# Ratio attention: value products in batches of eight key tiles, a ring of sixteen for the weights, and denominators placed between the numerators

## The chip, the cores and the metric

The kernel runs on one core of a Trainium2 chip. The metric is the device time of one execution in microseconds (us). Five engines of the core work beside each other, each through its own instructions in order, and wait for each other on semaphores: PE (matrix products), DVE (elementwise, also from PSUM), ACT (activation functions), POOL (elementwise, not from PSUM) and SP (which here issues the transfers).

## The reference, cut to what matters

A block of an attention and two layers behind it; the change touches only the first attention, over 4096 tokens with 16 heads of 16 channels, whose weights are a ratio of two products instead of a softmax:

```python
q = jax.nn.elu(q) + 1
k = jax.nn.elu(k) + 1
rot_q, rot_k = apply_rope(q), apply_rope(k)
attn_num = jnp.einsum('bhid,bhjd->bhij', rot_q, rot_k)
attn_denom = jnp.einsum('bhid,bhjd->bhij', q, k)
attn_weights = attn_num / attn_denom
out = jnp.einsum('bhij,bhjd->bhid', attn_weights, v)
```

Behind it come two layers of a windowed attention with a gated MLP, all in float32.

## The kernel before, in words

`ratio_attention` works through 128 bodies: 16 heads times 8 chunks of 512 queries (`BODIES = H * NC`). In a body the 4096 keys go by in 32 key tiles of 128 keys; two key tiles are a unit, four are a quad. So a body has 32 tiles, 16 units, 8 quads. What happens to each tile:

- PE makes the denominators of a unit (`den`, L543: two bf16 products of 96 rows and 512 columns into `ps_d`, which holds two units) and the numerator of one tile (`num`, L566: one such product into `ps_n`, which holds three tiles, `NRING = 3`). Query and key stand there as bf16 parts, six 16-row groups beneath each other.
- ACT takes the reciprocal square root of a unit's denominators out of `ps_d` into the ring `y` of eight units (L616); POOL squares it in place (L525) for eleven units of sixteen, ACT itself (L625) for the five in `ACT_SQ = (2, 5, 8, 11, 14)`. The result is one over the denominator.
- DVE multiplies numerator and `y` into the ring `wt` (L654, one instruction per tile; `WRING = 8` tiles of f32).
- PE multiplies `wt` with the values (`values`, L550): per quad four f32 products with 32 columns of weights, one for each group of 32 rows of `ps_o`, so that they stand side by side in the array. The trace records each as two instructions, so a quad is eight. They accumulate over the body; then DVE copies `ps_o` out (`copy_out`, L641) and SP stores it.

The order is written out by hand. PE goes in order: for each quad `num, den, num, den, num`, then `values` of the quad before, then the fourth `num`. The denominators run four units ahead (`AHEAD = 4`). Three waits on PE matter. A numerator waits until DVE has emptied its bank of the three, which is the tile three before; at the start of a body the banks do not line up (32 is no multiple of 3), so that tiles 0 and 1 take the banks of tiles 30 and 31 of the body before (`bank_before`):

```python
def num(tile):
    pe.wait_ge(w_ready, n * TILES + (bank_before(tile) + 1 + W0))
```

A denominator of unit u + 4 waits for the reciprocal square root of unit u + 2, which had the same half of `ps_d`:

```python
pe.wait_ge(rsqrt_done, n * UNITS + (u + AHEAD - 1 + RS0))
```

And `values` of a quad waits for that quad's four tiles of `wt`; the second one of a body also for the copy of `ps_o`. On the other engines: a reciprocal square root waits for its denominators and for the slot of `y`, eight units back; DVE waits for the numerator, for the square of the unit, and at every fourth tile for the value products that last read the slots of `wt`; the copy stands on DVE after the fourth tile of a body (`COPY_AT`). At the first body of every pair of heads POOL stages the pair's values into `v_pair` (L534) after square `STAGE_AT`, in two pieces.

Of the kernel before, what the change touches and what calls it, by code (L numbers as in the profile page):

```python
# [27 lines left out]
TILES = NB  # L28
UNITS = TILES // 2
YRING = 8  # L30
WRING = 8
NRING = 3
AHEAD = 4
STAGE_AT = 4
STAGE_CUT = 8
GROUPS = 4
QUADS = TILES // GROUPS
UNROLL = 2
COPY_AT = GROUPS
ACT_SQ = (2, 5, 8, 11, 14)  # L40
POOL_SQ = tuple(u for u in range(UNITS) if u not in ACT_SQ)

# [388 lines left out]
def ratio_attention(nc, a, v_all, parts, groups_out):  # L431
# [3 lines left out]
    with ExitStack() as t:  # L435
        def sb(name, shape, dt=F32):
            return t.enter_context(nc.sbuf_tensor(name, shape, dt))

        def sem(name):
            return t.enter_context(nc.semaphore(name))  # L440
# [5 lines left out]
        y = sb("y", [P, YRING, 2, CH])  # L446
        wt = sb("wt", [P, WRING, CH])
        v_pair = sb("v_pair", [P, NB, 2 * E])
# [9 lines left out]
        w_ready, av_done = sem("w_ready"), sem("av_done")  # L458
        out_copied, v_staged, out_stored = sem("out_copied"), sem("v_staged"), sem("out_stored")
# [4 lines left out]
        RS0, W0, AV0, STORED0 = 2, 2 * YRING, 1, 16 * GROUPS + ONE  # L464
        PAIR = 2 * NC

        def bank_before(tile):

            if tile >= NRING:
                return tile - NRING  # L470
            return max(x for x in range(TILES) if x % NRING == tile) - TILES

        def sq_wait(eng, n, u):
            if u in POOL_SQ:
                eng.wait_ge(sq_pool, n * len(POOL_SQ) + POOL_SQ.index(u) + 1)
            else:
                eng.wait_ge(sq_act, n * len(ACT_SQ) + ACT_SQ.index(u) + 1)
# [39 lines left out]
        @block.gpsimd  # L517
        def _(pool):
            nc.gpsimd.memset(wt[:], 0.0).then_inc(cleared, 1)
            nc.gpsimd.memset(v_pair[:], 0.0).then_inc(cleared, 1)  # L520

            def square(n, u):
                r = u % YRING
                pool.wait_ge(rsqrt_done, n * UNITS + (u + 1 + RS0))
                nc.gpsimd.tensor_tensor(y[:, r], y[:, r], y[:, r], ALU.mult).then_inc(sq_pool, 1)  # L525

            with pool.Fori(0, H // 2) as h2:
                for u in POOL_SQ:
                    square(h2 * PAIR, u)
                    if u == STAGE_AT:  # L530

                        pool.wait_ge(av_done, h2 * (PAIR * QUADS) + (1 + AV0))
                        for lo, hi in ((0, STAGE_CUT), (STAGE_CUT, NB)):
                            nc.gpsimd.tensor_copy(v_pair[:, lo:hi], v_all[:, lo:hi, ds(h2 * (2 * E), 2 * E)]).then_inc(v_staged, 1)  # L534
                with pool.Fori(1, PAIR) as n2:
                    for u in POOL_SQ:
                        square(h2 * PAIR + n2, u)

        @block.tensor
        def _(pe):  # L540
            def den(k_at, q_at, u):
                for j in (0, 1):
                    mm = nc.tensor.matmul(ps_d[:, u % 2, j, :], kf[:, ds(k_at + (2 * u + j) * P, P)], qf[:, ds(q_at, CH)],  # L543
                                          start=True, stop=True)
                mm.then_inc(den_done, 1)

            def values(quad):
                for g in range(GROUPS):
                    tile = quad * GROUPS + g
                    mm = nc.tensor.matmul(ps_o[32 * g:32 * g + 32, :], v_pair[:, tile, :], wt[:, tile % WRING, :],  # L550
                                          start=(quad == 0), stop=(quad == QUADS - 1))
                mm.then_inc(av_done, 1)

            pe.wait_ge(cleared, 2)
            pe.wait_ge(head_loaded, 16 * LOADS)

            for g in range(GROUPS):
                nc.tensor.matmul(ps_o[32 * g:32 * g + 32, :], v_pair[:, 0, :], wt[:, 0, :], start=True, stop=False)
            for u in range(AHEAD):
                if u >= 2:  # L560
                    pe.wait_ge(rsqrt_done, u - 1 + RS0)
                den(0, 0, u)
            def body(n, k_at, q_at, k_nx, q_nx, pair_index, next_head):
                def num(tile):
                    pe.wait_ge(w_ready, n * TILES + (bank_before(tile) + 1 + W0))
                    nc.tensor.matmul(ps_n[:, tile % NRING, :],  # L566
                                     kr[:, ds(k_at + tile * P, P)], qr[:, ds(q_at, CH)],
                                     start=True, stop=True).then_inc(num_done, 1)

                def den_ahead(u):  # L570
                    if next_head is not None and u + AHEAD == UNITS:
                        pe.wait_ge(head_loaded, next_head * (16 * LOADS) + 16 * LOADS)
                    pe.wait_ge(rsqrt_done, n * UNITS + (u + AHEAD - 1 + RS0))
                    if u + AHEAD < UNITS:
                        den(k_at, q_at, u + AHEAD)
                    else:
                        den(k_nx, q_nx, u + AHEAD - UNITS)

                for quad in range(QUADS):
                    num(quad * GROUPS)  # L580
                    den_ahead(2 * quad)
                    num(quad * GROUPS + 1)
                    den_ahead(2 * quad + 1)
                    num(quad * GROUPS + 2)

                    pe.wait_ge(w_ready, n * TILES + (quad * GROUPS + W0))
                    if quad == 1:
                        if pair_index is not None:
                            pe.wait_ge(v_staged, pair_index * 2 + 1)
                        pe.wait_ge(out_copied, n + 1)  # L590
                    if quad == 1 + STAGE_CUT // GROUPS and pair_index is not None:
                        pe.wait_ge(v_staged, pair_index * 2 + 2)
                    values((quad - 1) % QUADS)
                    num(quad * GROUPS + 3)

            with pe.Fori(0, BODIES // UNROLL) as m:
                at = pe.snap(m * UNROLL)
                nxt = pe.snap(at + UNROLL)
                for b in range(UNROLL):
                    here, there = at + b, (nxt if b == UNROLL - 1 else at + (b + 1))  # L600
                    body(here, pe.snap((here % PAIR) // NC * N), pe.snap(here % PAIR * CH),
                         pe.snap((there % PAIR) // NC * N), pe.snap(there % PAIR * CH),
                         here // PAIR if b == 0 else None, there // NC if b == UNROLL - 1 else None)
            pe.wait_ge(w_ready, BODIES * TILES + W0)
            values(QUADS - 1)

        @block.scalar
        def _(act):
# [21 lines left out]
        @block.vector  # L630
        def _(dve):
            dve.wait_ge(cleared, 1)
            dve.sem_inc(w_ready, W0)
            dve.sem_inc(av_done, AV0)
            dve.sem_inc(out_stored, STORED0)

            def copy_out(n):

                dve.wait_ge(av_done, n * QUADS + (1 + AV0))
                dve.wait_ge(out_stored, n * (16 * GROUPS) + ONE)  # L640
                nc.vector.tensor_copy(osb[:], ps_o[:]).then_inc(out_copied, 1)  # L641

            with dve.Fori(0, BODIES) as n:
                for tile in range(TILES):
                    u, quad = tile // 2, tile // GROUPS
                    if tile == COPY_AT:
                        copy_out(n)
                    dve.wait_ge(num_done, n * TILES + (tile + 1))
                    if tile % 2 == 0:
                        sq_wait(dve, n, u)  # L650
                    if tile % GROUPS == 0:

                        dve.wait_ge(av_done, n * QUADS + (quad + AV0))
                    nc.vector.tensor_tensor(wt[:, tile % WRING, :], ps_n[:, tile % NRING, :],  # L654
                                            y[:, u % YRING, tile % 2, :], ALU.mult).then_inc(w_ready, 1)
            copy_out(BODIES)
# [857 lines left out]
```

## Time and profile before

| | us |
|---|---|
| median of 3 runs | 5364.03 (5362.37 to 5370.12) |
| the profiled execution | 5366.66 |
| its span, first to last instruction | 5364.9 |
| busy PE, DVE, ACT, POOL | 4850.6, 4057.5, 3494.6, 3050.0 |

The span is what the profiler saw between the first and the last instruction, 1.8 us less than the same execution's time. Busy time is the sum of an engine's occupied time, in which overlapping instructions count once. Matrix products follow each other into the array before the one ahead has ended, so the start of the next one, not the duration, tells how long one holds the engine.

### The profile page before, as it was taken

To read this page: it belongs to the slowest core of one execution; us is meant where nothing else is said; L and a number is where in the kernel's file an instruction comes from. 1 tells how busy PE (TensorE), PEld (TensorE's weight loads), DVE (VectorE), ACT (ScalarE), POOL (GpSimd) and SP (SyncE) were. 2 spreads that over 40 slices of the span, in tenths; PEclk is the share of its full clock that TensorE was granted. 3 is DMA by queue.
4 is the path that set the end of the run, shared out by engine and by line. 5 is a ranking of instruction groups with operands and counts; after the bars stand their busy time and mean duration, and the time that the engine had idled before them with its cause. 6 is when DMAs were issued, how large, how long until landed. Compare 5 with 4: busy or idle time off the path is not lost. (4 is left out here: it accounts for less than half of the span.)

```text
span 5364.9 us, 98756 instructions
## 1 busy us (share of the span) xinstructions
PE 4850.6 (90%) x24816; PEld 2007.4 (37%) x24816; DVE 4057.5 (76%) x6006; ACT 3494.6 (65%) x4565; POOL 3050.0 (57%) x1898
## 2 busy tenths in 40 slices
PE   6769999999999999999999996688888988888798
PEld 3313333333333333333333332355554435555444
DVE  4758888888888888888888886677774237777523
ACT  3558888888888888888888884344443224444322
POOL 1368898998998988999989894112121002122100
PEclk9879999999999999999999998888888998888899
DMA  3441121021202210220222002200000000000000
GB/s 102 145 73 20 16 29 29 5 29 29 29 6 29 28 22 14 29 29 6 28 29 29 6 6 99 69 3 3 4 3 16 0 21 3 3 3 3 17 0 31
DMA packets 104983, 140.74 MB, mean 26 GB/s; under 512 B 41900, under 2 KB 78336, under 8 KB 98816
## 3 DMA queue, kind: packets, MB, share of 16 engines
q1 hardware_dynamic: 104960, 140.47, 12.8%
q8 instruction: 10, 0.16, 0.0%
q14 instruction: 13, 0.11, 0.0%
HBM read 94.26 MB, written 46.14 MB: 26 GB/s over the span
## 5 line engine op out<-in xcount | busy, mean ns | idle before, releaser
L654 DVE TENSOR_TENSOR wt<-ps_n,y 128x512 f32<-128x512 f32 x4096 | 2566.0, 684 | 364.4 <-PE ps_n L566 361.7
L525 POOL TENSOR_TENSOR y<-y 128x1024 f32<-128x1024 f32 x1408 | 2640.7, 1893 | 324.6 <-ACT y L616 319.8
L616 ACT ACTIVATE y<-ps_d 128x1024 f32<-128x1024 f32 x2048 | 1989.4, 1020 | 376.2 <-DVE wt L654 216.8
L566 PE MATMUL ps_n<-qr,kr 96*128 x4096 | 1408.8, 382 | 15.4 <-DVE wt L654 12.9
L543 PE MATMUL ps_d<-qf,kf 96*128 (+1 forms) x4104 | 1224.6, 380 | 0.3 <-ACT y L616 0.3
L550 PE MATMUL ps_o<-wt,v_pair 128*32 128x512 f32 x8200 | 1092.9, 605 | 0.8 <-DVE wt L654 0.8
L566 PEld LDWEIGHTS ps_n<-qr,kr 96*128 x4096 | 335.5, 97 | 1189.2 <-issue 939.5
L625 ACT ACTIVATE y<-y 128x1024 f32<-128x1024 f32 x640 | 677.2, 1058 | 8.2
L948 POOL TENSOR_TENSOR wa_u<-wa_u,wa_vs 128x256 f32<-128x256 f32 x66 | 48.2, 731 | 1050.9 <-DVE wa_vs L1116 1050.9
L543 PEld LDWEIGHTS ps_d<-qf,kf 96*128 (+1 forms) x4104 | 399.3, 97 | 456.2 <-issue 13.7
L1076 ACT ACTIVATE wa_pr<-wa_sm,wa_nmx 128x256 f32<-128x256 f32 x512 | 253.8, 497 | 449.5 <-DVE wa_nmx L1152 449.5
L973 PE MATMUL wa_ps_p<-w_qkv_l,wa_hst 128*128 128x512 f32 x792 | 380.8, 618 | 11.7 <-POOL wa_hst L938 11.7
L999 PE MATMUL wa_ps_t<-ident,wa_pr 128*128 128x128 f32 x1024 | 177.3, 329 | 231.4 <-DVE wa_pr L1158 231.4
L1362 DVE SCALAR_TENSOR_TENSOR mlp_hm<-mlp_ps_a,b,mlp_ge 128x512 f32<-128x512 f32 x96 | 72.0, 750 | 340.2 <-PE mlp_ps_a L1265 333.0
L1327 ACT ACTIVATE mlp_ge<-mlp_ps_g,b 128x512 f32<-128x512 f32 x96 | 65.9, 686 | 387.5 <-PE mlp_ps_g L1265 387.5
L550 PEld LDWEIGHTS ps_o<-wt,v_pair 128*32 128x32 f32 x8200 | 161.3, 108 | 414.8 <-DVE wt L654 269.0
L999 PEld LDWEIGHTS wa_ps_t<-ident,wa_pr 128*128 128x128 f32 x1024 | 140.1, 169 | 299.4 <-DVE wa_pr L1158 299.4
L1081 ACT ACTIVATE wa_pT<-wa_ps_t 128x1024 f32<-128x1024 f32 x128 | 131.0, 1024 | 139.6 <-PE wa_ps_t L999 139.6
L1009 PE MATMUL wa_ps_ov<-wa_pT,wa_vv 128*64 128x128 f32 x2048 | 221.6, 403 | 0.1
L973 PEld LDWEIGHTS wa_ps_p<-w_qkv_l,wa_hst 128*128 128x128 f32 x792 | 142.1, 192 | 187.5 <-issue 177.6
L1009 PEld LDWEIGHTS wa_ps_ov<-wa_pT,wa_vv 128*64 128x64 f32 x2048 | 201.0, 211 | 18.3 <-issue 17.8
L1229 POOL COPY mlp_hs<-f 128x512 f32 x16 | 9.8, 613 | 325.7 <-DVE mlp_cen L1343 299.6
(142 smaller groups left out, 4302.7 us busy)
## 6 DMA issues: line engine op xcount, KB each, us to landing
qk_part<-p SPq DMA_DIRECT2D x24, 1024.0 KB, 4.5
value_groups<-osb SPq DMA_DIRECT2D x512, 32.0 KB, 1.6
og<-value_groups SPq DMA_DIRECT2D x32, 512.0 KB, 7.4
qf<-qk_part SPq DMA_DIRECT2D x96, 128.0 KB, 4.5
kf<-qk_part SPq DMA_DIRECT2D x96, 128.0 KB, 7.7
qr<-qk_part SPq DMA_DIRECT2D x96, 128.0 KB, 10.9
kr<-qk_part SPq DMA_DIRECT2D x96, 128.0 KB, 14.2
w_qkv_l<-in_L_ffn_wqkv SPq DMA_DIRECT2D x3, 1536.0 KB, 6.9
```

The costliest lines, as they stand in the source:

```text
L525: nc.gpsimd.tensor_tensor(y[:, r], y[:, r], y[:, r], ALU.mult).then_inc(sq_pool, 1)
L543: mm = nc.tensor.matmul(ps_d[:, u % 2, j, :], kf[:, ds(k_at + (2 * u + j) * P, P)], qf[:, ds(q_at, CH)], start=True, stop=True)
L550: mm = nc.tensor.matmul(ps_o[32 * g:32 * g + 32, :], v_pair[:, tile, :], wt[:, tile % WRING, :], start=(quad == 0), stop=(quad == QUADS - 1))
L566: nc.tensor.matmul(ps_n[:, tile % NRING, :], kr[:, ds(k_at + tile * P, P)], qr[:, ds(q_at, CH)], start=True, stop=True).then_inc(num_done, 1)
L616: nc.scalar.activation(y[:, u % YRING], ps_d[:, u % 2], ACT.Abs_reciprocal_sqrt).then_inc(rsqrt_done, 1)
L625: nc.scalar.activation(y[:, q % YRING], y[:, q % YRING], ACT.Square).then_inc(sq_act, 1)
L654: nc.vector.tensor_tensor(wt[:, tile % WRING, :], ps_n[:, tile % NRING, :], y[:, u % YRING, tile % 2, :], ALU.mult).then_inc(w_ready, 1)
L973: mm = nc.tensor.matmul(ps_p[:, n, :], hst[:, par, k, :], w[:, k, n * INNER:(n + 1) * INNER], start=(k == 0), stop=(k == DH - 1))
L999: mm = nc.tensor.transpose(ps_t[:, hh // 2, ((hh % 2) * 2 + slot) * P:((hh % 2) * 2 + slot + 1) * P], pr[:, g, hh, slot * P:(slot + 1) * P ...
L1009: mm = nc.tensor.matmul(ps_o[FD * r:FD * r + FD, x, :], vv[:, slot, (2 * x + r) * FD:(2 * x + r + 1) * FD], pT[:, g, r * 2 + xx, slot, :], ...
L1076: nc.scalar.activation(pr[:, g, hh, :], sm[:, g, hh, :], ACT.Exp, bias=nmx[:, g, hh:hh + 1], accum_out=den[:, g, hh:hh + 1]).then_inc(s["e ...
L1081: nc.scalar.activation(pT[:, g].rearrange("p h s n -> p (h s n)"), ps_t[:].rearrange("p a n -> p (a n)"), ACT.Copy)\
```

## The change

Eight tiles make a batch (`BATCH`), and a body has four. The value products of a whole batch, eight, follow each other without anything between. `wt` has sixteen slots. DVE waits for the value products at every eighth tile, and the copy stands after the eighth tile. Of the eight numerators and four denominators of a batch, PE's order is `num, den, num, num, den, num, den, num, den, num, num`, then the value products of the batch before, then the eighth `num`. POOL stages `v_pair` after the seventh square instead of the fifth (`STAGE_AT`), and PE waits for both pieces at once. The number of instructions on each engine that compute something is the same.

```diff
-WRING = 8
+WRING = 16
-STAGE_AT = 4
+STAGE_AT = 6
-QUADS = TILES // GROUPS
+BATCH = 2 * GROUPS
+BATCHES = TILES // BATCH
-COPY_AT = GROUPS
+COPY_AT = BATCH
...
-                for quad in range(QUADS):
-                    num(quad * GROUPS)
-                    den_ahead(2 * quad)
-                    num(quad * GROUPS + 1)
-                    den_ahead(2 * quad + 1)
-                    num(quad * GROUPS + 2)
-
-                    pe.wait_ge(w_ready, n * TILES + (quad * GROUPS + W0))
...
-                    values((quad - 1) % QUADS)
-                    num(quad * GROUPS + 3)
+                for batch in range(BATCHES):
+                    tile, unit = batch * BATCH, batch * (BATCH // 2)
+                    num(tile)
+                    den_ahead(unit)
+                    num(tile + 1)
+                    num(tile + 2)
+                    den_ahead(unit + 1)
+                    num(tile + 3)
+                    den_ahead(unit + 2)
+                    num(tile + 4)
+                    den_ahead(unit + 3)
+                    num(tile + 5)
+                    num(tile + 6)
+
+                    pe.wait_ge(w_ready, n * TILES + (tile + W0))
+                    if batch == 1:
...
+                        pe.wait_ge(out_copied, n + 1)
+                    values((batch - 1) % BATCHES)
+                    num(tile + 7)
```

On PE, in the loop over bodies, from the last denominators of a quad (L543) over a numerator (L566) to a body's second value products (L550) and the numerator behind them, before (ISA and REGISTER_ALU rows hold the waits):

```order
L543 ISA [waits rsqrt_done]
L543 MATMUL ps_d<-qf,kf 128x512
...
L566 ISA [waits w_ready]
L566 MATMUL ps_n<-qr,kr 128x512
L589 ISA [waits w_ready]
L590 REGISTER_ALU [waits v_staged]
L550 MATMUL ps_o<-wt,v_pair 32x512 [waits out_copied]
L550 MATMUL ps_o<-wt,v_pair 32x512 x3
L565 REGISTER_ALU
L566 ISA [waits w_ready]
L566 MATMUL ps_n<-qr,kr 128x512
```

And the same place now, from the last denominators of a batch (L544) over two numerators (L567) to the value products (L551):

```order
L544 ISA [waits rsqrt_done]
L544 MATMUL ps_d<-qf,kf 128x512
...
L567 REGISTER_ALU [waits w_ready]
L567 MATMUL ps_n<-qr,kr 128x512
L566 REGISTER_ALU
L567 REGISTER_ALU [waits w_ready]
L567 MATMUL ps_n<-qr,kr 128x512
L597 ISA [waits w_ready]
L598 REGISTER_ALU [waits v_staged]
L551 MATMUL ps_o<-wt,v_pair 32x512 [waits out_copied]
L551 MATMUL ps_o<-wt,v_pair 32x512 x7
```

A run of value products has eight members instead of four; two numerators instead of one stand between it and the denominators ahead, and no denominator stands in it.

On DVE, at the start of the loop over bodies, the products into `wt` (L654) around the copy of `ps_o` (L641), before:

```order
L654 TENSOR_TENSOR wt<-ps_n,y 128x512 [waits sq_pool]
L648 REGISTER_ALU
L654 TENSOR_TENSOR wt<-ps_n,y 128x512 [waits num_done]
L639 REGISTER_ALU
L640 ISA [waits av_done]
L641 COPY osb<-ps_o 128x512 [waits out_stored]
L648 REGISTER_ALU
L477 ISA [waits num_done]
L654 TENSOR_TENSOR wt<-ps_n,y 128x512 [waits av_done,sq_act]
```

And now (L660 the products, L647 the copy):

```order
L660 TENSOR_TENSOR wt<-ps_n,y 128x512 [waits sq_pool]
L654 REGISTER_ALU
L660 TENSOR_TENSOR wt<-ps_n,y 128x512 [waits num_done]
L645 REGISTER_ALU
L646 ISA [waits av_done]
L647 COPY osb<-ps_o 128x512 [waits out_stored]
L654 REGISTER_ALU
L476 ISA [waits num_done]
L660 TENSOR_TENSOR wt<-ps_n,y 128x512 [waits av_done,sq_pool]
```

The copy moved from behind the fourth to behind the eighth product of a body, still right behind the first numerator that follows the value products.

## Rows read from the trace of the kernel before

**Rows 1.** The page: slices of the span, PE, DVE and granted clock.

```profile
PE   6769999999999999999999996688888988888798
DVE  4758888888888888888888886677774237777523
PEclk9879999999999999999999998888888998888899
```

**Rows 2.** Busy time in the stretch of the 128 bodies, by engine in the header's order.

```profile
core 0: us, PE busy (x) PEld busy (x) DVE busy (x) ACT busy (x) POOL busy (x), PEclk, DMA share, GB/s
328.00:3281.00 2953.00, 2935.49 (x16393) 895.26 (x16391) 2632.48 (x4225) 2589.30 (x2686) 2647.82 (x1424) 1.00 0.15 22
```

**Rows 3.** The page's groups: out<-in, count | busy, mean ns | idle before, releaser.

```profile
L654 DVE TENSOR_TENSOR wt<-ps_n,y 128x512 f32<-128x512 f32 x4096 | 2566.0, 684 | 364.4 <-PE ps_n L566 361.7
L525 POOL TENSOR_TENSOR y<-y 128x1024 f32<-128x1024 f32 x1408 | 2640.7, 1893 | 324.6 <-ACT y L616 319.8
L616 ACT ACTIVATE y<-ps_d 128x1024 f32<-128x1024 f32 x2048 | 1989.4, 1020 | 376.2 <-DVE wt L654 216.8
L566 PE MATMUL ps_n<-qr,kr 96*128 x4096 | 1408.8, 382 | 15.4 <-DVE wt L654 12.9
```

**Rows 4.** Timeline of PE, quads in the middle: start us, length, what, count.

```profile
2022.83 0.61 PE L566 MATMUL ps_n<-qr,kr 96*128 x2
2023.28 0.59 PE L543 MATMUL ps_d<-qf,kf 96*128 x2
2024.36 0.38 PE L566 MATMUL ps_n<-qr,kr 96*128 x1
2024.66 1.06 PE L550 MATMUL ps_o<-wt,v_pair 128*32 128x512 f32 x8
2025.66 0.61 PE L566 MATMUL ps_n<-qr,kr 96*128 x2
```

**Rows 5.** Timeline at 2010 to 2013 us, PE's second half of a quad's value products first.

```profile
2010.14 1.06 PE L550 MATMUL ps_o<-wt,v_pair 128*32 128x512 f32 x8
...
2010.59 0.61 PE L550 MATMUL ps_o<-wt,v_pair 128*32 128x512 f32 x4
2011.14 0.61 PE L566 MATMUL ps_n<-qr,kr 96*128 x2
2011.56 1.97 DVE L654 TENSOR_TENSOR wt<-ps_n,y 128x512 f32<-128x512 f32 x3 [0.34 <-PE ps_n L566]
2012.38 0.38 PE L566 MATMUL ps_n<-qr,kr 96*128 x1 [0.20 <-DVE wt L654]
```

**Rows 6.** Timeline of DVE over one body, from copy to copy.

```profile
2014.78 0.69 DVE L654 TENSOR_TENSOR wt<-ps_n,y 128x512 f32<-128x512 f32 x1 [0.54 <-PE ps_n L566]
2015.38 0.68 DVE L641 COPY osb<-ps_o 128x512 f32<-128x512 f32 x1
...
2020.43 2.48 DVE L654 TENSOR_TENSOR wt<-ps_n,y 128x512 f32<-128x512 f32 x4 [0.18 <-PE ps_n L566]
2023.26 2.48 DVE L654 TENSOR_TENSOR wt<-ps_n,y 128x512 f32<-128x512 f32 x4 [0.34 <-PE ps_n L566]
...
2038.41 0.68 DVE L641 COPY osb<-ps_o 128x512 f32<-128x512 f32 x1
```

**Rows 7.** Timeline: ACT behind a unit's denominators, and PE's weight loads beside value products.

```profile
2016.18 0.16 PEld L550 LDWEIGHTS ps_o<-wt,v_pair 128*32 128x32 f32 x8 [0.42 <-DVE osb L641]
2017.62 0.59 PE L543 MATMUL ps_d<-qf,kf 96*128 x2
2018.33 1.02 ACT L616 ACTIVATE y<-ps_d 128x1024 f32<-128x1024 f32 x1 [0.89 <-PE ps_d L543]
```

**Rows 8.** Timeline at the first body: PE's denominators behind ACT, and the first numerator.

```profile
322.25 1.93 PE L558 MATMUL ps_o<-wt,v_pair 128*32 128x512 f32 x8 [48.96 <-DMA kr<-qk_part]
325.26 1.94 ACT L616 ACTIVATE y<-ps_d 128x1024 f32<-128x1024 f32 x2 [28.38 <-PE ps_d L543]
326.34 1.95 PE L543 MATMUL ps_d<-qf,kf 96*128 96x512 bf16 x4 [0.34 <-ACT y L616]
328.08 0.63 PE L566 MATMUL ps_n<-qr,kr 96*128 x1
```

**Rows 9.** POOL's clearing of the ring, and the staging of a pair's values.

```profile
L519 POOL MEMSET wt<- 128x4096 f32 x1 | 3.5, 3511 | 5.3 <-POOLq L176 5.3
...
1808.25 1.16 POOL L534 COPY v_pair<-v_all 128x256 f32 x2
```

More of the change, by code:

```diff
@@ L530, in _ @@
                     if u == STAGE_AT:
-                        pool.wait_ge(av_done, h2 * (PAIR * QUADS) + (1 + AV0))
+                        pool.wait_ge(av_done, h2 * (PAIR * BATCHES) + (1 + AV0))
                         for lo, hi in ((0, STAGE_CUT), (STAGE_CUT, NB)):
@@ L545, in den, with values @@
                 mm.then_inc(den_done, 1)
-            def values(quad):
-                for g in range(GROUPS):
-                    tile = quad * GROUPS + g
+            def values(batch):
+                for at in range(BATCH):
+                    tile, g = batch * BATCH + at, at % GROUPS
                     mm = nc.tensor.matmul(ps_o[32 * g:32 * g + 32, :], v_pair[:, tile, :], wt[:, tile % WRING, :],
-                                          start=(quad == 0), stop=(quad == QUADS - 1))
+                                          start=(tile < GROUPS), stop=(tile >= TILES - GROUPS))
                 mm.then_inc(av_done, 1)
@@ L577, in den_ahead @@
                         den(k_nx, q_nx, u + AHEAD - UNITS)
-                for quad in range(QUADS):
-                    num(quad * GROUPS)
-                    den_ahead(2 * quad)
-                    num(quad * GROUPS + 1)
-                    den_ahead(2 * quad + 1)
-                    num(quad * GROUPS + 2)
-                    pe.wait_ge(w_ready, n * TILES + (quad * GROUPS + W0))
-                    if quad == 1:
+                for batch in range(BATCHES):
[13 more added lines that the diff above has]
+                    if batch == 1:
                         if pair_index is not None:
-                            pe.wait_ge(v_staged, pair_index * 2 + 1)
+                            pe.wait_ge(v_staged, pair_index * 2 + 2)
                         pe.wait_ge(out_copied, n + 1)
-                    if quad == 1 + STAGE_CUT // GROUPS and pair_index is not None:
-                        pe.wait_ge(v_staged, pair_index * 2 + 2)
-                    values((quad - 1) % QUADS)
-                    num(quad * GROUPS + 3)
+                    values((batch - 1) % BATCHES)
+                    num(tile + 7)
             with pe.Fori(0, BODIES // UNROLL) as m:
@@ L604, in _ @@
             pe.wait_ge(w_ready, BODIES * TILES + W0)
-            values(QUADS - 1)
+            values(BATCHES - 1)
         @block.scalar
@@ L637, in copy_out @@
             def copy_out(n):
-                dve.wait_ge(av_done, n * QUADS + (1 + AV0))
+                dve.wait_ge(av_done, n * BATCHES + (1 + AV0))
                 dve.wait_ge(out_stored, n * (16 * GROUPS) + ONE)
@@ L644, in _ @@
                 for tile in range(TILES):
-                    u, quad = tile // 2, tile // GROUPS
+                    u, batch = tile // 2, tile // BATCH
                     if tile == COPY_AT:
@@ L650, in _ @@
                         sq_wait(dve, n, u)
-                    if tile % GROUPS == 0:
-                        dve.wait_ge(av_done, n * QUADS + (quad + AV0))
+                    if tile % BATCH == 0:
+                        dve.wait_ge(av_done, n * BATCHES + (batch + AV0))
                     nc.vector.tensor_tensor(wt[:, tile % WRING, :], ps_n[:, tile % NRING, :],
```

## The prediction

> **What bounds the kernel now.** I read the page's slices first [rows 1]. From the fourth to the 25th of 40 slices PE stands at 9 with the granted clock at 9 too; that is the stretch of the 128 bodies, 2953 us of the 5364.9 us span, at a granted clock of 1.00, and PE is busy in 2935 us of it, DVE in 2632, ACT in 2589 and POOL in 2648 [rows 2]. So PE is the engine without slack there, and the others have 10 to 12% each. The groups say the same from the other side [rows 3]: DVE's idle time before its products is almost all for a numerator of PE (361.7 of 364.4 us), while PE's numerators waited 12.9 us in all for DVE.
>
> Then the timeline of a quad. From one numerator behind the value products to the next, 2022.83 to 2025.66, a quad takes 2.83 us on PE [rows 4]. Seven bf16 products later (2022.83 to 2024.36, 0.22 us each) the last numerator ahead of the value products starts; the value products start 0.30 us behind it, their second half 0.45 us later, and the next numerator 0.55 us behind that [rows 4, 5]. So an excursion into value products holds the numerators up for 1.30 us. DVE does its four products in 2.48 us and idles 0.34 us per quad [rows 6]: 0.69 us for one that starts fresh, 0.60 us for each that follows ((2.48 - 0.69) / 3). A body takes 23.03 us, from copy to copy [rows 6], which is eight quads (22.64) and 0.39 us at its start, where the numerator of tile 1 waits for DVE's product of tile 31 [rows 5].
>
> **What the change saves on PE.** Per batch one excursion goes. The two halves of the second quad join the first excursion, at 0.45 us a half if they follow as the second half follows the first, or 0.43 us if part of the 0.45 is the first half's start (an estimate: two spacings of a bf16 product, 2 x 0.217). I take 0.44. An excursion of eight then holds numerators up for 0.30 + 0.45 + 2 x 0.44 + 0.55 = 2.18 us. By PE's own work a batch would be 15 spacings and this, 3.30 + 2.18 = 5.48 us, against 2 x 2.83 = 5.66.
>
> **What is late next.** While PE is in the value products nobody fills `ps_n`, which holds three tiles. With the last numerator of a batch's seven issued, DVE has at most three products in hand, 3 x 0.60 = 1.80 us; the next numerator is 2.18 us away and DVE starts 0.43 us behind a numerator's start (2011.14 to 2011.56 [rows 5], 2022.83 to 2023.26 [rows 4, 6]). Before, four products were done in 2.83 us with idling to spare; now DVE runs dry in every batch, and PE cannot work ahead to make up for it, as the numerators need the banks and the denominators the two halves of `ps_d`. So I follow one batch as a chain. Time 0 is the start of the numerator behind the value products, tile 7; the batch that follows has tiles 8 to 15:
>
> - DVE starts on tile 7 at 0.43 and ends at 1.12. Tile 10 has its bank and starts 0.13 us after that (DVE's end is 2011.56 + 0.69 = 2012.25, the numerator stands at 2012.38 [rows 5]): 1.25, where PE alone would have been at 1.10.
> - The batch's second denominator pair follows, its second product at 1.25 + 2 x 0.22 = 1.69. ACT starts 0.49 us behind such a product (2017.62 + 0.22 to 2018.33 [rows 7]): 2.18, and takes 1.02 us [rows 3]: 3.20.
> - The fourth denominator pair needs that half of `ps_d`. PE follows ACT by 0.06 us (325.26 + 1.02 to 326.34 [rows 8]): 3.26, where PE had been free at about 2.9. Between them PE only had the third pair, which waits in the same way for the first.
> - Tiles 13 and 14: 3.26 + 2 x 0.22 = 3.70 and 3.92. The bank of tile 14 is free when DVE has done tile 11: 0.43 + 4 x 0.60 + 0.69 + 0.13 = 3.65, earlier, so ACT decides and not the bank.
> - The value products and the next numerator: 3.92 + 2.18 = 6.10 us.
>
> So a batch takes 6.10 us, where two quads took 5.66. Two of a body's four batches are worse. At the body's start tile 1 instead of tile 2 waits for the numerator behind the value products, with one more product behind the wait: 6.32. In the batch where the copy stands between tiles 7 and 8, DVE is 0.60 us late for all that follows: tile 11 starts at 1.63 + 0.69 + 0.13 = 2.45, and tile 14 waits for the bank until 3.43 + 0.69 + 0.13 = 4.25, that is 6.43. A body is then 2 x 6.10 + 6.32 + 6.43 = 24.95 us, 1.92 more than 23.03, and 128 bodies give **246 us**. With 0.43 or 0.45 for a half it is 10 us less or more.
>
> **What costs nothing.** The ring of sixteen is cleared on POOL by a memset twice as long, 3.5 us more [rows 9], in a stretch where PE waits 49 us for the first keys [rows 8]. The wait for a whole batch of `wt` is met long before: tile 7 is done at 1.12, the value products start at 4.2. DVE's wait for slots looks two batches back. POOL's eleven squares, 11 x 1.89 = 20.8 us, fit into 24.95 as they did into 23.03. The staging of `v_pair` comes eight times, 1.16 us each [rows 9], and is wanted a batch after it may start; should PE stand for it and for a square ahead of it, it is 8 x (1.16 + 1.89) = 24 us, below it is nothing, and I take nothing. Eight value products instead of four behind the last body add 0.9 us. All that is outside the 128 bodies stays.
>
> The sum is made against the profiled execution: 5366.7 + 246 + 0.9 = 5613.6 us. That execution stands 2.6 us above the median of the runs, so I say 5611.
>
> **The rivals.** *Only the bank binds.* If ACT answers sooner than the chain has it, tile 14 starts at 3.65 and a batch is 5.83 (5.85 at the body's start, 6.43 with the copy): 23.94 a body, 0.91 more, 116 us: 5480. For it: ACT is idle 376 us in all. Against: the links 0.49, 1.02 and 0.06 are each a row of their own.
>
> *The second four value products do not join.* If they cost what an excursion of their own costs, the eight hold the numerators up for 2 x 1.30 - 0.22 = 2.38 us, 0.20 more than I have, in 512 batches 102 us more: 5713. For it: no row shows more than two halves in a row. Against: the eight loads of a quad's value products are recorded within 0.16 us [rows 7], so that those of the second half lie under the first half's products, and the next ones could too. The Trainium skill ("TensorE: Matmul & The Clock Gate", "The mechanism") says that a weight load overlaps running products only where the row group is another one; all of these products use all rows, so by that rule each half would wait for its load and this rival would hold. The trace disagrees for the one step ahead that it shows, and a third and fourth half no run here has.
>
> *PE's saving arrives, and it gets faster.* The place is the same excursion: if DVE's supply bridges it, a batch is 5.48 us, a body 4 x 5.48 + 0.39 = 22.31, 0.72 less, and the time is 5366.7 - 92 = 5275 us. It decides from the point where the products in hand last longer than 2.18 + 0.43 = 2.61 us, which takes five banks at 0.60 us; there are three. The Trainium skill ("TensorEngine Tiling (Array Packing)", "Key Properties") says that a change of tiling mode drains TensorE. The trace agrees: 0.30 and 0.55 us on either side of the value products instead of 0.22 and 0.45. By this rule alone halving the excursions must pay, and it speaks for this rival.
>
> *Gain and loss cancel.* If the halves that join passed at 0.20 us each instead of 0.44, the eight of a body would give back 8 x 0.24 = 1.92 us, all that the chain costs: 5364. Nothing in the rows has a half at that pace.
>
> **How the numbers follow.** The forecast has a chance of 0.63, with a range of its own from 5580 to 5650 (0.06 us a batch either way, 31 us, and part of the staging above). Only the bank: 0.13. Not joined: 0.12. Slower than that by something unseen, such as a lower clock from PE's new gaps: 0.05. Faster: 0.05. Cancelled: 0.02. The range from 5475 to 5715 holds the forecast and the two rivals beside it, all but their outer halves. A difference of 0.2%, 11 us, is about what a measurement of this kernel can tell from no change (its three runs lie within 8 us). Slower by over 0.2% is 0.93, within 0.02, faster 0.05.
>
> **What would show it.** In the new profile the timeline of PE should have sixteen records of value products in a row, 1.88 us from the first of them to the next numerator, and 6.1 us from one such run to the next in the second half of a body, 6.3 and 6.4 in the first. DVE's idle time before its products should grow from 364 to about 600 us, in pieces of about 1.1 us, one per batch, still for a numerator; PE's numerators should show waits for DVE at the third tile of a batch, and its denominators waits for ACT at the fourth pair, which the trace before has not. DVE's, ACT's and POOL's own busy time stays. The prediction is wrong if DVE's stretches are not broken at the value products, or if numerators fill in ahead of them so that PE is busy throughout.

## The result: 5.0% slower, and the profile after

The changed kernel takes 5631.95 us (median of 4 runs, 5630.4 to 5636.45), the kernel before 5365.52 us beside it (median of 4). The ratio is 1.0497, with a 95% interval from 1.0484 to 1.051. The forecast was 5611 us in a range from 5475 to 5715; the increase is 266 us where 245 were forecast.

The page's groups of the changed kernel (line, engine, out<-in, count, busy us, mean ns, idle before and its releaser), for DVE's product, ACT's reciprocal square root, and PE's numerators and denominators:

```profile
L660 DVE TENSOR_TENSOR wt<-ps_n,y 128x512 f32<-128x512 f32 x4096 | 2553.3, 683 | 645.2 <-PE ps_n L567 619.6
L622 ACT ACTIVATE y<-ps_d 128x1024 f32<-128x1024 f32 x2048 | 2023.0, 1021 | 603.7 <-DVE wt L660 565.3
L567 PE MATMUL ps_n<-qr,kr 96*128 x4096 | 1389.9, 380 | 84.4 <-DVE wt L660 75.6
L544 PE MATMUL ps_d<-qf,kf 96*128 (+1 forms) x4104 | 1233.7, 382 | 115.4 <-ACT y L622 107.8
```

Against [rows 3], no instruction costs more: 683 ns for 684, 1021 for 1020. What grew is idling. DVE's idle time before its products went from 364.4 to 645.2 us, ACT's from 376.2 to 603.7. PE's numerators, which idled 12.9 us for DVE before, now idle 75.6 us for it, and its denominators 107.8 us for ACT. Three engines wait for each other in a ring, and none of the three is full: PE's busy share in the window below is 93% where [rows 2] had 99%.

Busy time of each engine in that stretch of the changed kernel, in the order PE, weight loads, DVE, ACT, POOL, then the granted clock:

```profile
328.00:3560.00 3232.00, 3016.80 (x16391) 959.26 (x16389) 2617.46 (x4223) 2625.49 (x2683) 2637.33 (x1424) 1.00 0.14 21
```

This window reaches 14 us past the bodies; from the first numerator (323.69) to the end of the last copy (3545.85) it is 3222 us. The clock stands at 1.00, the 2.4 GHz level, as before, so the new gaps did not lower it.

One batch of the changed kernel in the timeline (start, length, engine, line, out<-in, count, idle before); the batch begins with the numerator behind a run of value products at 2003.03:

```profile
2003.03 0.60 PE L567 MATMUL ps_n<-qr,kr 96*128 x2
2003.45 5.10 DVE L660 TENSOR_TENSOR wt<-ps_n,y 128x512 f32<-128x512 f32 x8 [1.10 <-PE ps_n L567]
2003.47 0.59 PE L544 MATMUL ps_d<-qf,kf 96*128 x2
2003.90 0.75 PE L567 MATMUL ps_n<-qr,kr 96*128 x2
2004.18 3.96 ACT L622 ACTIVATE y<-ps_d 128x1024 f32<-128x1024 f32 x4 [1.29 <-DVE wt L660]
2004.52 0.60 PE L544 MATMUL ps_d<-qf,kf 96*128 x2
2005.34 0.60 PE L544 MATMUL ps_d<-qf,kf 96*128 x2
2006.40 0.60 PE L544 MATMUL ps_d<-qf,kf 96*128 x2 [0.24 <-ACT y L622]
2006.84 0.59 PE L567 MATMUL ps_n<-qr,kr 96*128 x2
2007.37 1.92 PE L551 MATMUL ps_o<-wt,v_pair 128*32 128x512 f32 x16
2007.82 0.13 PEld L551 LDWEIGHTS ps_o<-wt,v_pair 128*32 128x32 f32 x4 [0.30 <-issue]
2008.25 0.13 PEld L551 LDWEIGHTS ps_o<-wt,v_pair 128*32 128x32 f32 x4 [0.30 <-issue]
2009.22 0.61 PE L567 MATMUL ps_n<-qr,kr 96*128 x2
...
2016.63 0.68 DVE L647 COPY osb<-ps_o 128x512 f32<-128x512 f32 x1
```

The reader is to see the sixteen records in a row at 2007.37, and at 2003.45 DVE's eight products in one stretch of 5.10 us with 1.10 us of nothing ahead of it. The batch is 2009.22 - 2003.03 = 6.19 us where two quads were 5.66 [rows 4]. The third numerator waits a little for its bank (0.75 us for the two at 2003.90, where two that follow each other freely take 0.60), and the fourth denominator pair at 2006.40 waits for ACT.

The idle times of these views leave out much of PE's waiting. A bf16 product is recorded as 0.38 us long, but the next can start 0.22 us behind it, so a wait shorter than 0.16 us stays hidden beneath the record ahead. The third pair at 2005.34 is such a case: no idle time is shown before it, although it starts 0.14 us behind the end of ACT's first operation (2004.18 + 1.02 = 2005.20). Counting by starts instead (what the distance between two starts has above 0.22 us, where the later one stands 0.13 us behind DVE's end or 0.14 us behind ACT's; mean of 100 bodies), numerators wait 1.63 us a body for their banks, and denominators 1.74 us for ACT. Before, one numerator a body waits 0.26 us for its bank, at the body's start, and no denominator waits for ACT. "By starts" means this count below.

The copy comes again at 2041.77:

```profile
2041.16 0.69 DVE L660 TENSOR_TENSOR wt<-ps_n,y 128x512 f32<-128x512 f32 x1 [1.10 <-PE ps_n L567]
2041.77 0.68 DVE L647 COPY osb<-ps_o 128x512 f32<-128x512 f32 x1
```

So a body takes 25.14 us; before it was 23.03 [rows 6]. 128 x 2.11 = 270 us, which is all of the difference and 4 us more: outside the bodies the changed kernel is a little shorter (its first numerator starts at 323.69 us, before at 328.08).

ACT's row at 2004.18 shows a limit of the view. Its idle time is put down to DVE (565.3 us in the groups), but ACT starts 0.49 us behind the second product of the first denominator pair (2003.47 + 0.22 = 2003.69), as [rows 7] has it, and the slots of `y` it needs had been read a batch earlier. So it is in the whole trace for about 572 of its 600 us of idling in pieces over 0.05 us. The wait is for the denominators; DVE's first product behind its dry spell only falls into the same moment.

### The profile page after: what moved, and what is told of

Read it like the earlier page. It is cut to its first block and busy times, and to the rows that moved or that the text cites. A ratio compares the mean times of both kernels' runs of the same rounds, so it can differ in the third digit from the quotient of the medians.

```text
span 5629.3 us, 98196 instructions
## 1 busy us (share of the span) xinstructions
PE 4931.1 (88%) x24824; PEld 2068.6 (37%) x24824; DVE 4042.5 (72%) x6006; ACT 3533.8 (63%) x4565; POOL 3049.3 (54%) x1898
## 5 line engine op out<-in xcount | busy, mean ns | idle before, releaser
L660 DVE TENSOR_TENSOR wt<-ps_n,y 128x512 f32<-128x512 f32 x4096 | 2553.3, 683 | 645.2 <-PE ps_n L567 619.6
L622 ACT ACTIVATE y<-ps_d 128x1024 f32<-128x1024 f32 x2048 | 2023.0, 1021 | 603.7 <-DVE wt L660 565.3
L567 PE MATMUL ps_n<-qr,kr 96*128 x4096 | 1389.9, 380 | 84.4 <-DVE wt L660 75.6
L544 PE MATMUL ps_d<-qf,kf 96*128 (+1 forms) x4104 | 1233.7, 382 | 115.4 <-ACT y L622 107.8
L551 PE MATMUL ps_o<-wt,v_pair 128*32 128x512 f32 x8208 | 986.9, 598 | 0.8 <-DVE wt L660 0.8
L567 PEld LDWEIGHTS ps_n<-qr,kr 96*128 x4096 | 352.8, 96 | 1106.7 <-issue 859.7
L544 PEld LDWEIGHTS ps_d<-qf,kf 96*128 (+1 forms) x4104 | 394.5, 96 | 691.7 <-issue 443.6
L551 PEld LDWEIGHTS ps_o<-wt,v_pair 128*32 128x32 f32 x8208 | 214.1, 109 | 466.3 <-issue 338.2
L1087 ACT ACTIVATE wa_pT<-wa_ps_t 128x1024 f32<-128x1024 f32 x128 | 131.0, 1024 | 139.2 <-PE wa_ps_t L1005 139.2
L1164 DVE TENSOR_TENSOR wa_pr<-wa_pr,wa_rden 128x1024 f32<-128x1024 f32 x128 | 191.5, 1496 | 4.4
```

The lines of the kernel that those rows point to most:

```text
L567: nc.tensor.matmul(ps_n[:, tile % NRING, :], kr[:, ds(k_at + tile * P, P)], qr[:, ds(q_at, CH)], start=True, stop=True).then_inc(num_done, 1)
L622: nc.scalar.activation(y[:, u % YRING], ps_d[:, u % 2], ACT.Abs_reciprocal_sqrt).then_inc(rsqrt_done, 1)
L1164: nc.vector.tensor_tensor(pr[:, g], pr[:, g], bcast(rden[:, g, :], 2, 2 * P), ALU.mult).then_inc(s["probs"], 1)
```

## The experiments

All of them are compared with the kernel before on the same chip; its median was between 5361 and 5365 us. "Body" is the mean distance from a body's first numerator to the next body's, in the middle of the stretch.

**The value products in two runs of four again, the rest of the change kept.**

```diff
+                    pe.wait_ge(w_ready, n * TILES + (tile - GROUPS + W0))
...
+                    values((batch - 1) % BATCHES, 0, GROUPS)
                     num(tile + 3)
                     den_ahead(unit + 2)
                     num(tile + 4)
                     den_ahead(unit + 3)
                     num(tile + 5)
                     num(tile + 6)
...
-                    values((batch - 1) % BATCHES)
+                    values((batch - 1) % BATCHES, GROUPS, BATCH)
```

> The changed kernel with one part undone: the value products of a batch stand in two runs of four (behind the batch's third and seventh numerator), while the spread denominators, the ring of sixteen and the copy behind the eighth tile stay. Theory (numerator - DVE - numerator - denominators - ACT - denominators - value products form one chain per batch, and the run of eight lengthens it): the chain loses two halves of 0.43 us per batch, but the spread denominators still wait for ACT, so the body takes about 23.7 us, 5447 us in all, between the two kernels. Rival 1 (the run of eight is the whole loss): 23.0 us, 5365 us. Rival 2 (the spread of the denominators is the whole loss): 25.1 us, 5632 us.

Measured: 5434.43 us, ratio 1.0133 (1.0116 to 1.015), body 23.59 us. Both rivals fall: the run of eight is not the whole loss, and neither is the spread. About 70 us are left with the runs at four, and 198 us come with the run of eight. PE's timeline of this run shows what is left:

```profile
2002.40 0.39 PE L568 MATMUL ps_n<-qr,kr 96*128 x1
2004.23 1.06 PE L551 MATMUL ps_o<-wt,v_pair 128*32 128x512 f32 x8
2005.23 0.61 PE L568 MATMUL ps_n<-qr,kr 96*128 x2
2006.10 0.75 PE L568 MATMUL ps_n<-qr,kr 96*128 x2
2007.22 1.06 PE L551 MATMUL ps_o<-wt,v_pair 128*32 128x512 f32 x8
```

The quad with one pair behind each numerator takes 2.83 us (2002.40 to 2005.23), as before. In the next one two numerators follow each other at 2006.10, and the second is held for about 0.16 us (0.75 us for the two, where two that follow each other freely take 0.59 to 0.61): its bank is not free yet. The two runs of value products stand 2.99 us apart. By starts four numerators a body wait for their banks, 0.66 us in all, and no denominator waits for ACT. So the total came within 13 us of the forecast, but the wait that the forecast named, of the spread denominators for ACT, is not what is left: with runs of four the bank is.

**The denominators back at their old places, the run of eight kept.**

```diff
                     num(tile + 1)
-                    num(tile + 2)
                     den_ahead(unit + 1)
+                    num(tile + 2)
                     num(tile + 3)
-                    den_ahead(unit + 2)
                     num(tile + 4)
-                    den_ahead(unit + 3)
+                    den_ahead(unit + 2)
                     num(tile + 5)
+                    den_ahead(unit + 3)
                     num(tile + 6)
```

> The changed kernel with the denominators back at the places they had in two quads (behind numerators 1, 2, 5 and 6 of a batch), the run of eight kept. Theory (the chain through ACT sets the batch): the last two pairs get more time behind the first two, but the fourth pair still waits for ACT where a square of ACT's stands ahead; body about 24.7 us, 5577 us. Rival 1 (the three banks alone set it, DVE runs dry for the length of the run whatever the denominators do): no difference from the changed kernel, 5632 us. Rival 2 (the spread is the whole loss): 5365 us.

Measured: 5542.66 us, ratio 1.0328 (1.0311 to 1.0346), body 24.42 us. The order of the denominators is worth 89 us of the change's 266 with nothing else changed, so that the banks alone do not set the time. The size was missed by 34 us: I had the fourth pair wait for ACT's squares. The groups of this run in the middle of the stretch say that ACT holds up no denominator any more (0.0 us), and that the numerators wait for DVE instead:

```profile
L567 PE MATMUL ps_n<-qr,kr 96*128 x3537 | 1242.4, 380 | 160.6 <-DVE wt L660 158.3
L544 PE MATMUL ps_d<-qf,kf 96*128 x3538 | 1056.5, 380 | 0.0
```

By starts it is the same: nine numerators a body wait 2.70 us for their banks, and no denominator waits for ACT. With the links through ACT relaxed, the three banks are the limit.

**The ring of sixteen alone, in the kernel before** (`WRING = 16`, nothing else).

> The kernel before with the ring of sixteen alone. Theory: DVE never waits for a slot of the ring, so nothing moves: 5365 us, within 8. Rival (the longer ring itself costs or gains, by where it lies or by slots that were waited for): more than 10 us either way.

Measured: 5364.04 us, ratio 0.9995 (0.9985 to 1.0004). The deeper ring costs and gains nothing by itself.

**The changed kernel with a shorter link at ACT.**

```diff
-nc.scalar.activation(y[:, u % YRING], ps_d[:, u % 2], ACT.Abs_reciprocal_sqrt)
+nc.scalar.activation(y[:, u % YRING, :, :CH // 2], ps_d[:, u % 2, :, :CH // 2], ACT.Abs_reciprocal_sqrt)
```

> The changed kernel with the reciprocal square root of half of the columns of each key tile (the other half of y stays zero, so half of the weights is left out); squares, numerators, products and value products as they were. One link of the chain gets shorter, from 1.02 to about 0.6 us. Theory (the chain through DVE, ACT and the two halves of ps_d sets the batch at 6.17 us, with the three banks right behind at 5.83): the fourth denominator pair stops waiting, the bank of the batch's seventh numerator takes over, the body takes about 24.0 us, 5490 us in all. Rival 1 (DVE's dry spell during the run of eight is all of the loss, ACT has slack): 5632 us. Rival 2 (ACT alone is the loss): 5365 us.

Measured: 5483.26 us, ratio 1.0228 (1.021 to 1.0245), body 23.97 us. (For the half that stays zero POOL also clears `y` once, ahead of the bodies.) The groups of this run, in the middle of the stretch:

```profile
L568 PE MATMUL ps_n<-qr,kr 96*128 x3604 | 1235.3, 380 | 77.9 <-DVE wt L661 66.5
L545 PE MATMUL ps_d<-qf,kf 96*128 x3603 | 1077.9, 381 | 0.0
L623 ACT ACTIVATE y<-ps_d 128x512 f32<-128x512 f32 x1802 | 1048.2, 595 | 1107.9 <-DVE wt L661 885.4 <-PE ps_d L545 211.1
```

ACT's operation fell from 1021 to 595 ns, the denominators' idle time is gone, and the numerators' stays. By starts the denominators' wait fell from 1.74 to 0.46 us a body, three pairs of 0.15 us each, all hidden in this view, while the numerators' is 1.79 us. An engine that idled 604 us gave back 149 us of the time when it was made faster: it was in the chain, not at its limit. And the chain did not shorten by all of the 0.43 us: the timeline has 1869.74 for one batch's first numerator and 1875.54 for the next one's, 5.80 us, and the two numerators ahead of the run are 0.27 us apart instead of 0.22, held by the bank of the second. The fourth pair at 1872.67 still starts 0.37 us behind the numerator ahead of it, 0.14 us behind the end of the first of ACT's two operations (1871.93 + 0.60 = 1872.53). But the bank comes last: the banks' limit, forecast as 5.83 us, took over at the forecast place.

```profile
1869.74 0.60 PE L568 MATMUL ps_n<-qr,kr 96*128 x2
1871.93 1.25 ACT L623 ACTIVATE y<-ps_d 128x512 f32<-128x512 f32 x2 [0.44 <-PE ps_d L545]
1872.30 0.38 PE L568 MATMUL ps_n<-qr,kr 96*128 x1
1872.67 0.60 PE L545 MATMUL ps_d<-qf,kf 96*128 x2
1873.11 0.65 PE L568 MATMUL ps_n<-qr,kr 96*128 x2
1873.68 1.92 PE L552 MATMUL ps_o<-wt,v_pair 128*32 128x512 f32 x16
1875.54 0.61 PE L568 MATMUL ps_n<-qr,kr 96*128 x2
```

**The changed kernel with a shorter link at DVE.**

```diff
-nc.vector.tensor_tensor(wt[:, tile % WRING, :], ps_n[:, tile % NRING, :],
-                        y[:, u % YRING, tile % 2, :], ALU.mult)
+nc.vector.tensor_tensor(wt[:, tile % WRING, :CH // 2], ps_n[:, tile % NRING, :CH // 2],
+                        y[:, u % YRING, tile % 2, :CH // 2], ALU.mult)
```

> The changed kernel with DVE's product on half of the columns (half of the weights is left out); the copy of ps_o and all else as it was. DVE's product falls from 0.69 to about 0.42 us and from 0.60 to about 0.33 us for one that follows, so the three banks last no time at all for DVE, but a numerator finds its bank free sooner. Theory: the chain keeps all its links but one, which is 0.27 us shorter, so a batch is about 5.9 us and the body about 24.3 us, 5525 us in all, although DVE has more than 10 us of slack in each body. Rival (DVE's supply and pace set the batch): PE's own work, 22.3 us a body, 5275 us.

Measured: 5522.62 us, ratio 1.0303 (1.0286 to 1.032), body 24.28 us. Its groups in the middle of the stretch:

```profile
L660 DVE TENSOR_TENSOR wt<-ps_n,y 128x256 f32<-128x256 f32 x3559 | 1388.9, 421 | 1254.3 <-PE ps_n L567 1182.4 <-issue 28.5
L567 PE MATMUL ps_n<-qr,kr 96*128 x3558 | 1136.0, 380 | 1.3
L544 PE MATMUL ps_d<-qf,kf 96*128 x3558 | 1065.2, 381 | 107.0 <-ACT y L622 61.8
```

The numerators hardly wait for a bank any more (1.3 us of idle time; by starts two a body, 0.29 us), a product of DVE's is over a third shorter, and still the kernel is 3% slower than before. The denominators idle 107.0 us; the view names ACT for 61.8 of them, but every pair that idles starts 0.14 us behind ACT's end, and by starts it is 2.27 us a body. The chain through ACT holds without the banks' help.

**Both at once.** The two edits above together.

> The changed kernel with both halvings at once: the reciprocal square root and DVE's product each on half of the columns (half of the weights left out). Theory: the chain of a batch falls from 6.17 us by 0.27 (DVE) and 0.43 (ACT) to 5.47, PE's own work of a batch is 5.41 to 5.48, and the banks are free early, so the batch runs at PE's pace and what the run of eight saves on PE is seen: a body about 22.3 us, 5275 us, below the 22.63 us a body of the run with value products in fours and no waits on PE. Rival 1 (the run of eight costs PE itself something, such as its weight loads): no faster than 5310 us. Rival 2 (POOL's squares, 20.8 us a body, or another wait on y takes over): between 5310 and 5400 us.

Measured: 5290.11 us, ratio 0.9862 (0.9846 to 0.9879), body 22.45 us. With both links short the run of eight does pay: 75 us less than the kernel before, and 0.18 us a body less than the best order with fours (22.63, below). PE is busy 2874 us of the 2882 us stretch, though not without a wait:

```profile
328.00:3210.00 2882.00, 2874.42 (x16398) 960.60 (x16396) 1663.29 (x4225) 1798.10 (x2685) 2633.66 (x1425) 1.00 0.15 22
```

So the saving on PE is real, and in the changed kernel it is lost behind the chain. Rivals 1 and 2 of this run fall; 15 us of the forecast are missing, a body being 22.45 instead of 22.3. The batch does not quite run at PE's pace either: by starts three denominator pairs a body still wait for ACT (0.46 us) and two numerators for a bank (0.29 us), each under 0.2 us, so that the busy time covers nearly all of it. Without them a body would be about 21.7 us (an estimate: 22.45 less these two).

**Another order for the run of eight.**

```diff
                     num(tile + 3)
-                    den_ahead(unit + 2)
                     num(tile + 4)
-                    den_ahead(unit + 3)
+                    den_ahead(unit + 2)
                     num(tile + 5)
+                    den_ahead(unit + 3)
                     num(tile + 6)
+                    num(tile + 7)
...
                     values((batch - 1) % BATCHES)
-                    num(tile + 7)
```

> The changed kernel with another order of a batch: numerators 1, denominators, 2, 3, denominators, 4, 5, denominators, 6, denominators, 7, 8, and then the run of eight value products, so all eight numerators stand ahead of it; the run of eight stays. Theory (the loss is a chain of waits which an order can shorten): the second pair is issued with the same wait, but the fourth has 0.86 us more ahead of it, and the batch falls to what the banks allow; body about 24.0 us, 5485 us. Rival 1 (DVE is dry for the length of the run whatever the order): 5632 us. Rival 2 (with the order mended the run of eight pays): under 5350 us.

Measured: 5507.86 us, ratio 1.0273 (1.0255 to 1.029), body 24.17 us. 124 us of the 266 come back by order alone, 23 fewer than forecast. Rivals 1 and 2 fall. The groups in the middle of the stretch:

```profile
L660 DVE TENSOR_TENSOR wt<-ps_n,y 128x512 f32<-128x512 f32 x3576 | 2178.8, 682 | 371.2 <-PE ps_n L567 247.7 <-ACT y L631 123.5
L567 PE MATMUL ps_n<-qr,kr 96*128 x3576 | 1281.5, 380 | 81.4 <-DVE wt L660 28.9
```

By starts nine numerators a body wait 2.12 us for their banks, and three denominator pairs 0.33 us for ACT: the rest of the loss is mostly the banks. DVE, which frees them, idles here not only for numerators but also 123.5 us for ACT's squares, a wait that the forecast did not have. What each of the two is worth was not tried, nor whether yet another order would do better.

**The kernel before with the bank mismatch moved.** This follows from the same reading: the 0.39 us at a body's start [rows 5, 6] is a numerator that waits for a bank.

```diff
+        def bank(tile):
+            return tile if tile < NRING else (tile + 1) % NRING
+
...
-                    nc.tensor.matmul(ps_n[:, tile % NRING, :],
+                    nc.tensor.matmul(ps_n[:, bank(tile), :],
```

> The kernel before with another order of the three banks in a body: tiles 0, 1, 2 take banks 0, 1, 2 and tile t from 3 on takes (t + 1) mod 3, so that the two tiles that reuse a bank after two tiles instead of three are 3 and 4 instead of 0 and 1. Tile 3 stands behind the value products and needs DVE's tile 1, tile 4 follows and needs tile 2; by the trace of before both are done by then. Theory (a numerator's wait for its bank is what adds 0.39 us at each body's start): a body loses 0.38 us and is 22.65 us, 5317 us in all. Rival 1 (another wait, for ACT or for the squares, stands right behind it): 5365 us. Rival 2 (tile 3 or 4 waits in its place): 5365 us or more.

Measured: 5324.59 us, ratio 0.9925 (0.9908 to 0.9941), body 22.72 us. Faster than both kernels. At the body's start the two numerators behind the value products are tiles 3 and 4 of that body, and the second starts 0.09 us late, behind its bank, which is all that is left of the 0.39 us. The timeline of this run there (both numerators in one row, 0.70 us for 0.61 elsewhere):

```profile
1784.03 0.70 PE L569 MATMUL ps_n<-qr,kr 96*128 x2
1784.56 0.60 PE L546 MATMUL ps_d<-qf,kf 96*128 x2
```

**The same with the denominators ahead of the numerators of a quad.**

```diff
                 for quad in range(QUADS):
-                    num(quad * GROUPS)
                     den_ahead(2 * quad)
-                    num(quad * GROUPS + 1)
+                    num(quad * GROUPS)
                     den_ahead(2 * quad + 1)
+                    num(quad * GROUPS + 1)
                     num(quad * GROUPS + 2)
```

> The kernel before with the order of the banks of the run banks, and the denominators of a quad ahead of its first and second numerator instead of behind them. Theory (with the banks' order PE is the bound and works without a gap, 2.83 us a quad): no more to be had from the place of the denominators, 5320 us, within 10 of the run banks. Rival (ACT and POOL, which get the denominators 0.2 us sooner, were still holding PE somewhere): 10 us or more below it.

Measured: 5312.98 us, ratio 0.9909 (0.9893 to 0.9926), body 22.63 us, the fastest kernel of the study with all of the computation in it. It is 11.6 us below the run before it, where the theory allowed 10, and so on the rival's side of the line, though the two ran beside different measurements of the kernel before (5364.45 and 5361.44 us), which takes 3 us off. The rival's reason is not what the traces show: the last 0.09 us of the body's start, a wait for a bank and not for ACT, are gone, and no product of PE waits for anybody, by idle time or by starts:

```profile
L569 PE MATMUL ps_n<-qr,kr 96*128 x3818 | 1301.5, 382 | 0.0
L546 PE MATMUL ps_d<-qf,kf 96*128 x3818 | 1135.5, 379 | 0.0
```

22.63 is eight quads of 2.83 us. Its interval overlaps that of the run before it, so that the step from 22.72 to 22.63 rests on the traces.

## Why the prediction came out, step by step

*What PE saves.* Forecast: the excursion of eight holds numerators up for 2.18 us. In the timeline above it is 2009.22 less 2007.06 (the second of the two numerators at 2006.84), 2.16 us. The halves that join follow at 0.43 us (the weight loads behind 2007.37 come at 2007.82 and 2008.25, and mark where a half begins), the lower end of my estimate; I had taken 0.44. By the starts of its products PE's own work is 15 x 0.216 + 2.16 = 5.40 us a batch, not 5.48, where I had rounded the spacing up to 0.22. In the forecast that changes little, as waits decide there; the rival in which PE's saving arrives had that saving too small by it.

*The second four join.* The rival in which they cost a full excursion falls. The Trainium skill ("TensorE: Matmul & The Clock Gate", "The mechanism") has one sentence by which weight loads overlap running products only where the row group differs, and another that also lets a load run ahead into the background weight buffer; the prediction named only the first. The rows of the changed kernel disagree with the first and fit the second: the loads for the third half are recorded at 2007.82, where the second half begins, all on the same rows, and the half costs 0.43 us like the others.

*DVE runs dry.* Forecast: idle time about 600 us, in pieces of about 1.1 us, one a batch. Measured: 645.2 us, in pieces of 1.10 us in three batches of a body and 0.93 in the one with the copy. The Trainium skill ("Perfetto Trace Analysis", "Optimization Strategy") says that the same gap repeating on the engine that should be saturated can mean too little SBUF or PSUM for the next tile. That engine is PE here, and the trace agrees as far as it goes: by starts its waits are for the three banks of `ps_n` (1.63 us a body) and, by way of ACT, for the two halves of `ps_d` (1.74 us). No run here gave it more of either.

*The chain.* The links, read from the batch at 2003.03: DVE starts 0.42 later; the third numerator behind it follows at 2004.27 (1.25 behind the start, as forecast); the second pair's last product at 2004.74; the fourth pair at 2006.40, 3.37 behind the start where I had 3.26; the last numerator at 2007.06, 4.03 for 3.92; the next batch at 6.19 for 6.10.

*The term that was mis-sized* is the link from ACT's end to the denominators it frees. I took 0.06 us from the one place where before shows it, the first body [rows 8]; in the changed kernel the pairs that wait start 0.14 us behind the end of the reciprocal square root that frees them (above, ACT's first one ends at 2004.18 + 1.02 = 2005.20, and the third pair starts at 2005.34). It is 0.08 us in each of three batches of a body (the one with the copy ends on the bank): 0.24 x 128 = 31 us. The halves at 0.43 give back 10 us. Together that is 21 us of the 24 by which the bodies grew more than forecast (270 us for 246); the other 3 lie in hundredths of the remaining steps. That the medians missed by 21 us as well is in part luck, as outside the bodies the changed kernel became shorter, where the sum had it 0.9 us longer. By batch: 6.39, 6.40, 6.17 and 6.17 us were measured (the mean distances of the numerators behind the value products, from the body's start on), where 6.32, 6.43, 6.10 and 6.10 were forecast.

*What costs nothing.* The ring of sixteen by itself moved nothing, as measured; for the staging and the longer memset nothing is left over in the difference, which the bodies more than make up for, but they were not tried alone.

*Why slower at all.* The bank-only rival (5480) is about what one sees when ACT's link is shortened (5483), although three short waits for ACT stay; the rival in which PE's saving arrives (5275) is about what one sees when both links are (5290), although waits are left there too. The two limits stand close behind each other, and removing either uncovers the next: 149 us from ACT's link, 109 from DVE's, 342 from both.

What stays open: why the denominators ahead of the first body follow ACT at 0.06 us and those that wait later at 0.14.

## What to carry to other kernels

Before a longer uninterrupted run on one engine, count what the others have in hand while it lasts: three tiles of 0.60 us do not bridge 2.16 us, and no engine's busy share shows that ahead. Where a kernel's engines pass work in a ring (numerator, product, bank, denominators, square root, buffer), add the links up, with the waits' own 0.13 to 0.49 us; an engine that idles a fifth of the time can be in that sum. A ring of buffers whose length does not divide the loop meets itself once a round: put the meeting where the wait is already covered, which here was worth 0.75%.

## What the runs showed of the hardware

PE's wait for ACT ends 0.14 us behind ACT's end in steady work, its wait for DVE 0.13 us, while DVE starts 0.43 us and ACT 0.49 us behind the start of the product that releases them. Value products in a row keep 0.43 us a half, up to four halves, with each half's weights loaded while the one ahead runs. And ACT's reciprocal square root costs 1021 ns for 1024 columns and 595 for 512, DVE's product 683 ns for 512 columns and 421 for 256, so that a halved operation keeps well over half of its time.
